# Segment maxima of the edge softmax taken on 128 partitions instead of 8, with the GAT edge factors made by GpSimd

**Profile.** How to read it: one execution, slowest core, us unless ns; L and a number is a source line. 1 busy time by engine, 2 the same in 40 slices (tenths; PEclk the granted TensorE clock), 3 DMA queues, 4 the chain that set the end, 5 groups by cost and what they waited for, 6 DMA issues and landing times. The chain is left out here.

```text
span 2973.7 us, 42071 instructions
## 1 busy us (share of the span) xinstructions
PE 2312.1 (78%) x10808; PEld 1717.7 (58%) x10808; DVE 1914.9 (64%) x4810; ACT 1136.2 (38%) x2419; POOL 1202.0 (40%) x1006
## 2 busy tenths in 40 slices
PE   3329959997999938969888849945776679999375
PEld 2217748885888836756666648842422268888232
DVE  8828859994222345549999955566699932222578
ACT  0003338994222213327666633310077732222023
POOL 1745426773222200018777733300199822221136
PEclk7659979998999978989888879977899989999687
DMA  1133347773122102135444333301599941111225
GB/s 43 38 113 118 121 137 230 245 229 137 57 60 60 56 19 84 63 122 170 147 148 147 120 133 107 106 21 46 203 339 357 346 139 57 56 56 49 75 79 178
DMA packets 176385, 372.56 MB, mean 125 GB/s; under 512 B 37848, under 2 KB 41930, under 8 KB 175516
## 3 DMA queue, kind: packets, MB, share of 16 engines
q1 hardware_dynamic: 125748, 214.14, 21.0%
q0 software_dynamic: 50560, 157.58, 17.6%
HBM read 243.48 MB, written 128.21 MB: 125 GB/s over the span
## 5 line engine op out<-in xcount | busy, mean ns | idle before, releaser
L577 POOL DMA_INDIRECT qkv_xo<-x_d,other_idx x80 | 76.0, 950 | 532.8 <-PE qkv_ps_tk L566 505.0
L1300 DVE TENSOR_TENSOR qkv_prod<-qkv_ps_k,qkv_q 128x512 f32<-128x512 f32 x80 | 55.3, 692 | 314.0 <-PE qkv_ps_k L559 314.0
L577 POOL DMA_INDIRECT ffn_g<-edge_out_d,place x80 | 96.1, 1202 | 300.2 <-DMA ffn_b2n<-in_ln_b 280.2
L1340 ACT ACTIVATE values<-qkv_ps_v 128x512 f32 (+1 forms) x80 | 47.8, 597 | 392.8 <-PE qkv_ps_v L559 392.8
L577 POOL DMA_INDIRECT res_g<-edge_out_d,place x80 | 111.4, 1392 | 213.5 <-DMA res_shift<-in_gat_b 198.0
L1289 DVE TENSOR_TENSOR qkv_x_o_lo<-qkv_ps_to,qkv_x_o_hi 128x512 fp32r<-128x512 f32 x80 | 55.3, 692 | 178.0 <-ACT qkv_x_o_hi L1328 177.9
L1507 PE MATMUL res_ps_y<-res_x,packed 128*128 128x512 f32 x160 | 91.5, 654 | 82.9 <-DMA res_g<-edge_out_d,place 48.3
L392 POOL DMA_INDIRECT table_d<-pay,slot x80 | 114.1, 1426 | 66.0 <-issue 66.0
L1827 PE MATMUL ffn_ps_f<-ffn_w,ffn_hid 65*128 65x512 f32 x160 | 95.5, 680 | 58.1 <-ACT ffn_hid L1791 56.2
L1564 POOL TENSOR_TENSOR sage_y<-sage_x,sage_half 128x512 f32<-128x512 f32 x80 | 103.8, 1297 | 85.3 <-ACT sage_z L631 67.2
L876 ACT ACTIVATE agg_hi<-agg_ps_t 128x512 fp32r<-128x512 f32 x80 | 47.9, 598 | 227.6 <-PE agg_ps_t L566 227.6
(11 more groups left out here) (320 smaller groups left out, 7651.7 us busy)
## 6 DMA issues: line engine op xcount, KB each, us to landing
edge_out_d<-agg_o SPq DMA_DIRECT2D x80, 256.0 KB, 2.0
sage_x<-in_x SPq DMA_DIRECT2D x80, 256.0 KB, 3.2
x_d<-sage_z SPq DMA_DIRECT2D x80, 256.0 KB, 2.7
ffn_x<-x_d SPq DMA_DIRECT2D x80, 256.0 KB, 2.7
x_d<-ffn_z SPq DMA_DIRECT2D x80, 256.0 KB, 2.0
res_x<-x_d SPq DMA_DIRECT2D x80, 256.0 KB, 5.0
x_d<-res_z SPq DMA_DIRECT2D x80, 256.0 KB
out<-res_z SPq DMA_DIRECT2D x80, 256.0 KB
```

Source lines behind the costliest of these rows:

```text
L577: nc.gpsimd.indirect_dma_start(out=out, out_offset=None, in_=table, in_offset=bass.IndirectOffsetOnAxis(ap=idx[:, t.m:t.m + 1], axis=0)).t ...
L1300: nc.vector.tensor_tensor(prod[:, b, :], ps_k[:], q[:, b, :], ALU.mult).then_inc(k_read, 1)
```

**Old kernel.**

- time, median of 3 runs: 2973.74 us (2973.31 to 2977.11)
- the profiled execution: 2975.51 us, its span 2973.7 us
- mean granted TensorE clock: 0.883 of full speed
- busy: TensorE, VectorE, ScalarE, GpSimd: 78%, 64%, 38%, 40% of the span
- softmax stage of layer 1, VectorE's first to last instruction: 1069.98 to 1110.83 us
- softmax stage of layer 2 (GAT), the same: 1967.92 to 2025.64 us
- softmax stage of layer 3, the same: 2766.03 to 2806.86 us
- GpSimd, one 128x512 f32 tensor_tensor (in another stage): 1274 ns

**Task.**

```python
e = jnp.einsum('ehd,ehd->eh', k[src], q[dst]) / np.sqrt(DK)      # layer 1; layer 3 alike, by src
m = jax.ops.segment_max(e, dst, num_segments=n)
ex = jnp.exp(e - m[dst])
...
e = jax.nn.leaky_relu(e_src + e_dst, NEG_SLOPE)                  # layer 2 (GAT)
e = e * (1.0 + et_emb[edge_type])
e = e * edge_weight[:, None]
e_max = jnp.zeros((n, h_), x.dtype).at[dst].max(e)
e = jnp.exp(e - e_max[dst])
```

**Change tried.** The three softmax stages no longer go through DRAM. The turned scores stay as 128 partitions (16 tiles x 8 heads) x 128 slots in three chunks, and each (tile, head) row is scanned by itself. The ends of the rows are spread by a mask and moved by one matmul to 8 partitions x 40 tiles, joined there by two scans of 41, sent back by a second matmul, and the rows are scanned again with the right start values. The breaks are stored eight times over, once per head, so that they can be loaded in the new layout; the constants grow by 152 columns. The GAT factor (1 + embedding) x weight is made by GpSimd during the GAT `edge_products`, one of eight terms after every fourth tile's gathers, and the subtraction's sign is turned, with the exponential in three pieces.

```diff
+    head_of, tile_of = np.arange(P) % H, np.arange(P) // H
+    same_head = (head_of[:, None] == np.arange(H)).astype(np.float32)
+    spread = np.zeros((P, P), np.float32)
+    spread[:H] = same_head.T
+    same_tile = (tile_of[:, None] == np.arange(TPC)).astype(np.float32)
+    packed = np.concatenate([c[k] for k in CONSTS] + [heads.reshape(P, KC * H), part[:, :1], eps, same_head, spread, same_tile], axis=1)
...
-                sp.dma_start(order.breaks, breaks[:, n, :]).then_inc(written, 16)
+                sp.dma_start(order.breaks.rearrange("(t h) s -> t h s", h=H),
+                             breaks[:, n, :].unsqueeze(1).to_broadcast([ET, H, P])).then_inc(written, 16)
...
+            cube = [P, ET, H]
+            by_tile = lambda m: m.rearrange("p (t h) -> p t h", h=H)
+            def add_type(pool, k):
+                if k == 0:
+                    pool.wait_ge(emb_loaded, 16)
+                    nc.gpsimd.memset(gain[:], 1.0).then_inc(gained, 1)
+                nc.gpsimd.tensor_scalar(pick[:], order.type_col[:], float(k), None, ALU.is_equal).then_inc(gained, 1)
+                pool.wait_ge(gained, 3 * k + 2)
+                nc.gpsimd.tensor_tensor(by_tile(term[:]), pick[:].unsqueeze(2).to_broadcast(cube),
+                                        emb[:, bass.ts(k, H)].unsqueeze(1).to_broadcast(cube), ALU.mult).then_inc(gained, 1)
+                pool.wait_ge(gained, 3 * k + 3)
+                nc.gpsimd.tensor_tensor(gain[:], gain[:], term[:], ALU.add).then_inc(gained, 1)
+                pool.wait_ge(gained, 3 * k + 4)
+                if k == NTYPE - 1:
+                    nc.gpsimd.tensor_tensor(by_tile(gain[:]), by_tile(gain[:]), order.weight_col[:].unsqueeze(2).to_broadcast(cube), ALU.mult)
             def step(t):
                 r = t.slot(G)
                 if t.reuses(G):
...
                     pool.wait_ge(g_key[r], 16 * t.turn(G))
                 gather(nc, t, order.other_idx, table, xo[:, r, :], g_other[r])
                 gather(nc, t, order.key_idx, table, xk[:, r, :], g_key[r])
+                if not attention and t.m % 4 == 3 and t.m // 4 < NTYPE:
+                    add_type(pool, t.m // 4)
...
-def softmax_weights(nc, s, order, name, scores, gat=False):
-    EH = ET * H
+def softmax_weights(nc, s, order, name, scores, gain=None):
...
-        scratch_in, scratch_back = s.scratch
+        ps_ends, ps_start = f.psum("ends", [P, 512]), f.psum("start", [P, 512])
+        (brk_in, blanked, masked, turned, fwd_local, top_local, ends_ready, spread_done, ends_turned, joint_ready, ahead_done,
+         both_done, start_turned, start_spread, start_ready, fwd_done, top_done, turned2, diff, gat_chain) = (f.sem(n) for n in (
+             "brk_in", "blanked", "masked", "turned", "fwd_local", "top_local", "ends_ready", "spread_done", "ends_turned",
+             "joint_ready", "ahead_done", "both_done", "start_turned", "start_spread", "start_ready", "fwd_done", "top_done",
+             "turned2", "diff", "gat_chain"))
         @f.block.sync
         def _(sp):
-            sp.dma_start(brk[:], order.breaks.rearrange("t p -> (t p)").partition_broadcast(H)).then_inc(brk_in, 16)
-            if gat:
-                sp.dma_start(emb[:], s.inputs["et_emb"].partition_broadcast(P)).then_inc(loads, 16)
-            sp.wait_ge(copied, NC)
             for c, (lo, w) in enumerate(chunks):
-                sp.dma_start(scratch_in[lo:lo + w, :], turned_sb[0:w, c, :]).then_inc(out1, 16)
-            sp.wait_ge(out1, 16 * NC)
-            sp.dma_start(by_head[:].rearrange("h (t s) -> h t s", s=P),
-                         scratch_in.rearrange("(t h) s -> h t s", h=H)).then_inc(in1, 16)
-            sp.wait_ge(back_done, 2)
-            sp.dma_start(scratch_back.rearrange("(t h) s -> h t s", h=H),
-                         back[:].rearrange("h (t s) -> h t s", s=P)).then_inc(out2, 16)
-            sp.wait_ge(out2, 16)
-            for c, (lo, w) in enumerate(chunks):
-                sp.dma_start(back_sb[0:w, c, :], scratch_back[lo:lo + w, :]).then_inc(in2, 16)
+                sp.dma_start(brk[0:w, c, :], order.breaks[lo:lo + w, :]).then_inc(brk_in, 16)
+            sp.wait_ge(brk_in, 16 * NC)
+        def scan_ahead(c, w, out, first):
+            return nc.vector.tensor_tensor_scan(out, brk[0:w, c, :], ps[c][0:w, 0:P], first, ALU.add, ALU.max)
+        def scan_back(c, w, last):
+            return nc.vector.tensor_tensor_scan(top[0:w, c, 0:P - 1][:, ::-1], brk[0:w, c, 1:P][:, ::-1],
+                                                fwd[0:w, c, 0:P - 1][:, ::-1], last, ALU.add, ALU.max)
         @f.block.vector
         def _(dve):
-            n = [0]
-            def link(ins):
-                n[0] += 1
-                ins.then_inc(chain, 1)
-                dve.wait_ge(chain, n[0])
-            sc = scores[:]
-            if gat:
-                link(nc.vector.tensor_scalar(term[:], sc, 0.2, None, ALU.mult))
-                link(nc.vector.tensor_tensor(sc, sc, term[:], ALU.max))
-                dve.wait_ge(loads, 16)
-                link(nc.vector.memset(gain[:], 1.0))
-                cube = [P, ET, H]
-                v3 = lambda a: a.rearrange("p (t h) -> p t h", h=H)
-                for k in range(NTYPE):
-                    link(nc.vector.tensor_scalar(pick[:], order.type_col[:], float(k), None, ALU.is_equal))
-                    link(nc.vector.tensor_tensor(v3(term[:]), pick[:].unsqueeze(2).to_broadcast(cube),
-                                                 emb[:, bass.ts(k, H)].unsqueeze(1).to_broadcast(cube), ALU.mult))
-                    link(nc.vector.tensor_tensor(gain[:], gain[:], term[:], ALU.add))
-                link(nc.vector.tensor_tensor(sc, sc, gain[:], ALU.mult))
-                link(nc.vector.tensor_tensor(v3(sc), v3(sc), order.weight_col[:].unsqueeze(2).to_broadcast(cube), ALU.mult))
+            if gain is not None:
+                nc.vector.scalar_tensor_tensor(scores[:], scores[:], 0.2, scores[:], ALU.mult, ALU.max).then_inc(gat_chain, 1)
+                dve.wait_ge(gat_chain, 1)
+                nc.vector.tensor_tensor(scores[:], scores[:], gain[:], ALU.mult).then_inc(gat_chain, 1)
+                dve.wait_ge(gat_chain, 2)
             nc.vector.memset(scores[0:1, :], FAR).then_inc(masked, 1)
+            nc.vector.memset(ends[:], 0.0).then_inc(blanked, 1)
+            nc.vector.memset(both[:], 0.0).then_inc(blanked, 1)
+            nc.vector.memset(joint[:, ET:ET + 1], FAR).then_inc(blanked, 1)
+            dve.wait_ge(blanked, 1)
+            dve.wait_ge(brk_in, 16 * NC)
+            for c, (lo, w) in enumerate(chunks):
+                nc.vector.tensor_reduce(ends[0:w, 2, c:c + 1], brk[0:w, c, 1:P], X, ALU.min).then_inc(ends_ready, 1)
             for c, (lo, w) in enumerate(chunks):
                 dve.wait_ge(turned, c + 1)
-                nc.vector.tensor_copy(turned_sb[0:w, c, :], ps[c][0:w, 0:P]).then_inc(copied, 1)
-            dve.wait_ge(in1, 16)
-            dve.wait_ge(brk_in, 16)
-            link(nc.vector.tensor_tensor_scan(fwd[:], brk[:], by_head[:], FAR, ALU.add, ALU.max))
-            nc.vector.tensor_tensor_scan(back[:, 0:SLOTS - 1][:, ::-1], brk[:, 1:SLOTS][:, ::-1], fwd[:, 0:SLOTS - 1][:, ::-1],
-                                         fwd[:, SLOTS - 1:SLOTS], ALU.add, ALU.max).then_inc(back_done, 1)
-            nc.vector.tensor_copy(back[:, SLOTS - 1:SLOTS], fwd[:, SLOTS - 1:SLOTS]).then_inc(back_done, 1)
-            dve.wait_ge(turned2, NC)
+                scan_ahead(c, w, fwd[0:w, c, :], FAR).then_inc(fwd_local, 1)
             for c, (lo, w) in enumerate(chunks):
+                dve.wait_ge(fwd_local, c + 1)
+                scan_back(c, w, fwd[0:w, c, P - 1:P]).then_inc(top_local, 1)
+                nc.vector.tensor_copy(ends[0:w, 1, c:c + 1], fwd[0:w, c, P - 1:P]).then_inc(ends_ready, 1)
+            for c, (lo, w) in enumerate(chunks):
+                dve.wait_ge(top_local, c + 1)
+                nc.vector.tensor_copy(ends[0:w, 0, c:c + 1], top[0:w, c, 0:1]).then_inc(ends_ready, 1)
+            dve.wait_ge(ends_ready, 3 * NC)
+            nc.vector.tensor_tensor(spread_in[:].rearrange("p j c q -> p (j c) q"),
+                                    ends[:].rearrange("p j c -> p (j c)").unsqueeze(2).to_broadcast([P, 3 * NC, TPC]),
+                                    s.same_tile.unsqueeze(1).to_broadcast([P, 3 * NC, TPC]), ALU.mult).then_inc(spread_done, 1)
+            dve.wait_ge(ends_turned, 1)
+            nc.vector.tensor_copy(joint[:, 0:ET], ps_ends[0:H, 0:ET]).then_inc(joint_ready, 1)
+            dve.wait_ge(joint_ready, 1)
+            dve.wait_ge(blanked, 3)
+            nc.vector.tensor_tensor(joint[:, 1:ET + 1], joint[:, 1:ET + 1], ps_ends[0:H, W:W + ET], ALU.max).then_inc(joint_ready, 1)
+            dve.wait_ge(joint_ready, 2)
+            nc.vector.tensor_tensor_scan(ahead[:], ps_ends[0:H, 2 * W - 1:2 * W + ET], joint[:], FAR, ALU.add, ALU.max).then_inc(ahead_done, 1)
+            dve.wait_ge(ahead_done, 1)
```

(92 more changed lines are left out.)

**Outcome.** The kernel now needs 3.3% less time.

The kernel took 2875.91 us (median of 4 runs, 2875.47 to 2878.37) against 2975.23 us before (4 runs, 2973.31 to 2977.11): 0.9669 of the time, 95% interval 0.9654 to 0.9683, or 99.3 us less. The profiled executions have spans of 2873.7 and 2973.7 us.

A forecast was written before the change was run, and what follows sets the result against it. Softmax stages alone between barriers were taken to cost the whole kernel their chain: 27.5 us less in each attention stage and 44 in the GAT stage, sum 99, about 2 given back, net 97; forecast 2877 us, range 2862 to 2894.

The forecast's parts named there:

- What the stage's chain loses, the whole kernel loses: Softmax stages: they run alone between two barriers, other engines idle, so 27.5 us less per attention stage shortens the kernel equally.
- A scan costs by the element, about 2.1 ns, with a small start: Softmax scans: 10.81 us for 5120 elements is per-element cost, so 128 elements take about 0.36 us with a start cost.
- the strongest objection: Softmax scans: 10.81 us is mostly fixed instruction cost, twelve take 130 us a stage, kernel near 3,230 us; slower 0.02.
- The term for the scans: Softmax stage after the change: twelve scans of 128 elements at about 0.36 us each, 4.3 us.
- A stage of 13.3 us after the change: Attention softmax stage: load of breaks 2.80, scans 4.3, small VectorE operations 4, matmuls and transposes 1.8, last subtractions 0.4 us.
- 44 us in the GAT stage: GAT softmax stage: from 57.7 to 13.5 us, its two remaining factor operations hidden behind the load of the breaks.
- Eight GpSimd terms of 2 us that hide: GAT edge products: eight terms of 2 us, one every fourth tile, fit GpSimd's 2.75 us idle per tile, costing near nothing.
- About 2 us given back by the constants and the store of the breaks: Outside the softmax stages: larger constants and an eightfold store of the breaks add about 2 us.
- the 45 by the rows of before: Follow-up forecast, softmax trips restored with 8 partitions: 15 us a stage more than after the change, 45 us in all.

**Why the prediction was right.**

The main cause: the softmax stages stand between barriers with nothing beside them, and their serial chain became shorter in all its parts. In an attention layer the stage went from 40.83 to 12.45 us. Of those 28.4 us, 13.3 are the scans (from 21.71 us for two scans of 5120 slots on 8 partitions to 8.38 us for twelve of 128 slots on up to 128 partitions with the joining between them), 6.3 the DRAM trip ahead of them (the scores stored, and loaded again as 8 partitions) and 8.7 the one behind. In the GAT layer about 17 us more went, with the edge factors and the separate clamp, from 57.72 to 12.48 us. The three stages lost 101.95 us; 1.95 us were given back elsewhere; the measured time fell from 2975.23 to 2875.91 us.

- *What the stage's chain loses, the whole kernel loses.* Right. The long stretches between the stages changed by -0.31 and -0.99 us out of 857 and 740. With both scans of the kernel before cut to 128 slots and its trips kept, the kernel lost 61.7 us, and its three stages 62.5 us in the trace. The higher mean clock of TensorE (0.902 for 0.883) is no cause: between the stages the granted clock was 0.89 and 0.95 before and 0.89 and 0.96 after, while in the third stage before it was 0.51, close to the lower of its two levels (1.2 of 2.4 GHz); taking 102 us at about 0.5 out of 2973.7 us at 0.883 leaves a mean near 0.90. One part of this step was too simple: "nothing else is in flight" while the stage runs. At the start of the two attention stages the load of the breaks was, and the store of the turned scores beside it took 3.45 and 3.55 us, against 2.67 in the GAT stage, where that load had long ended.
- *A scan costs by the element, about 2.1 ns, with a small start.* Right in kind, the strongest objection (a fixed price of some 10 us a scan) wrong: 8 partitions x 128 slots took 0.41 us where 5120 slots took 10.81. The price put on that objection was off as well: with twelve scans at 130 us in place of 4.3, the forecast of 2877 us becomes about 3254, not 3,230. The term for the scans was sized low: 0.38 to 0.48 us a scan in place of 0.36, 5.3 us for the twelve in place of 4.3.
- *A stage of 13.3 us after the change.* 12.45 us, nearer than its parts, which erred both ways. The load of the breaks, priced at 2.80 us from three loads of the same size, took 2.90 from issue to consumer (2693.67 to 2696.57). The scans were 1.0 us low; all the rest together, summed at 9.0 us, came to 7.2, in part because steps overlapped: the last transposes began at 2704.85, while the scans ran until 2705.54. That the two errors partly cancelled was luck.
- *44 us in the GAT stage.* 45.24. With the GAT factors alone moved to GpSimd, trips and scans as before, the kernel lost 14.3 us. The 16.56 us ahead of the mask were not all edge factors, as the prediction had them: 4.04 of them were VectorE's wait for the load of the embeddings.
- *Eight GpSimd terms of 2 us that hide.* The size was low, 2.29 us each in the trace (0.33 + 0.74 + 1.22), still less than the 2.75 us that GpSimd idled at a gather, and it did not matter: TensorE's stretch, from its first transpose of the GAT edge products to the softmax stage, grew from 202.0 to 202.6 us.
- *About 2 us given back by the constants and the store of the breaks.* The sum was right, 1.95 us, with some luck: the store alone shows 2.5 us, the constants nothing, and the other stretches changed by -1.0 to +0.6 us.

One thing that the prediction did not ask is why the trips were so dear. Put back into the kernel after the change, over 128 partitions, they cost 31.0 us in three stages; put back with 8 partitions on the narrow side, as they had been, 39.8 us. So part of their price was the narrow layout too: between these two kernels a store of 160 KB from 8 partitions took 4.36 us (4.91 before the change) where three stores of the same bytes from 128 partitions took 2.63. For the trips over 128 partitions 48 us had been expected; that took the price of before for the price of any trip, and was wrong by that. About 5 us lie between 39.8 and the 45 by the rows of before. In the third stage 0.85 us of it is the store of the turned scores beside the load of the breaks, and 0.41 and 0.55 us are the two transfers with 8 partitions, which took longer before the change; why they did is open.

The number of DMA engines may be one reason for the direction; no run tries it by itself. The transfer from 8 partitions shows 8 small packets behind its 320 rows, those over 128 partitions 16 each, and the store of the breaks, from 40 partitions, 10. The Trainium skill, in "DMA: Bandwidth & Descriptors" (section "Why a DMA increments its semaphore by 16 and not by 1"), says that a transfer is divided over the largest number of engines up to 16 that divides the slowest dimension of both sides, and that each of these engines posts one completion; by that the counts 8, 16 and 10 are the engines at work. The trace agrees in the counts. The number of engines need not be the whole difference: by the busy shares of 16 engines the packets of the store from 8 partitions together took 19.6 us (25.0% over 4.9 us), those of the three stores from 128 partitions 9.4 us (22.0% over 2.67 us), for the same 320 rows, so a row also took about twice as long, and what made it so is open.

**What to carry to other kernels.**

Look for stages where every engine but one waits between two barriers: there the sum of the chain is the time, and it can be added up from the rows (here 13.3 us forecast, 12.45 measured). A layout with few partitions and long rows (here 8 x 5120) is paid twice, in the length of each instruction and in the transfers to and from it; a second pass over the rows with a small join (here two matmuls with 0.75 us of waiting each) was much cheaper. Work that does not depend on the data of the stage belongs into the idle time of an engine in the stage before, if the rows show that idle time to be longer than the work.

**What the runs showed of the hardware.**

- A scan with add and max took 385 ns for 128 slots and 10,811 ns for 5120: 2.09 ns a slot (10,426 ns over 4992 slots) and about 0.12 us to start, on 128 partitions much as on 8 (0.41 us for 128 slots on 8). With its first value read from a tile instead of a constant it took 455 ns.
- Transfers of 160 KB with 8 partitions on one side took 4.3 to 4.9 us from issue to the next step; split in three over 128, 128 and 64 partitions they took 2.6 to 3.0 us, and 3.45 and 3.55 us in the two stages of the kernel before where a load of 160 KB to 8 partitions had been issued some 1.6 us ahead.
- GpSimd's sum of two 128x320 f32 tiles took 1.22 us on the mean, and its product with two broadcast operands, of the same size, 0.74 us.
